# Expert loop of a fused Perceiver kernel: a third buffer for the cast down weights, and down products ahead of up products on TensorE

## Chip, cores and metric

The kernel runs on one core of a Trainium2 chip. The metric is the device time of one execution in microseconds (us); several executions are timed and their median is taken. Profiles come from one execution each.

## What is computed

A two-layer Perceiver over 64 samples with 64 query rows of width 256 and a context of 256 rows: cross attention, self attention and a quantised feed-forward layer, then masked cross attention, self attention with a position bias, and a mixture of experts. Only the last part is touched. Each of the 4096 rows is routed to 4 of 32 experts, and each expert takes its first 256 rows:

```python
h = jax.nn.silu(jnp.einsum('ecd,edi->eci', xe, W1)) * jnp.einsum('ecd,edi->eci', xe, W3)
ye = jnp.einsum('eci,eid->ecd', h, W2)
...
yrows = ye[eid, posc] * gflat[:, None]
out = yrows.reshape(-1, K, D).sum(axis=1)
out = out + jax.nn.silu(X @ sw1.T) * (X @ sw3.T) @ sw2.T
```

Here `xe` is 32 x 256 x 256, W1 and W3 are 32 x 256 x 128 and W2 is 32 x 128 x 256. The weights are bf16; the kernel casts them to fp32 and multiplies in fp32.

## The kernel before

A long pipelined loop over 32 tiles of 128 rows does everything up to the routing; GpSimd scatters the rows to `expert_in`, sorted by expert. Then comes a loop over the experts, written for each engine by `skewed`: in round c an engine runs each of its parts for expert c less the part's lag, in the order in which the parts are listed. An engine runs its instructions in the order written; semaphores tie the engines together. With e the expert of a part, the parts are:

- SyncE (SP): `load_rows` (lag 0) brings the expert's 256 rows into one of two buffers once the turn of e-2 is done; `load_weights` brings W1, W3 and W2 (bf16) into one of two buffers once the casts of e-2 are done.
- TensorE: `expert_turn` (lag 0) transposes the rows into psB, four transposes; `expert_up` (lag 1) multiplies by W1 and W3 into psS (even experts) or psW (odd ones), four products; `expert_down` (lag 2) multiplies the gated activations by W2 into psC, two products. In the trace an fp32 product appears as two matmul passes, so these are 4, 8 and 4 rows per expert. The up products wait for the turned rows (`ex_xT_in`) and the casts (`ex_weights`), the down products for VectorE's last step (`ex_act`, "h").
- ScalarE: copies the turned rows to SBUF (lag 0, line 957), takes the exponential of one half of the up products (lag 1, line 1143), and copies the down products to SBUF, scaled by each row's gate (lag 2, line 1153).
- VectorE: `expert_weights` (lag 0) casts W2 (line 1665) and W1 and W3 (line 1666) to fp32, after waiting for the loads and for the down product of e-2, which frees both fp32 buffers; `expert_up` (lag 1) has four dependent steps, plus one (line 1672), reciprocal (1674), product with the first half (1676), product with the second half (1678).
- GpSimd: `expert_add` (lag 2, line 1254) adds the scaled rows to the output by two indirect DMAs per expert, in turn to `out` and `out_odd`. ScalarE's scaled copy and the adds also wait for the adds of e-2.

After the loop the two outputs are loaded, added (line 1685) and stored.

SBUF is reused: the expert buffers are cut out of areas of the first loop. The profile therefore names them by those: `qk` holds the expert's rows, turned rows, activations and results, `cx` the bf16 weights and the rows' numbers and gates, `cxT` the fp32 weights. Products run through a helper, line 616, and transposes of this loop through line 932. The helper that writes the order is

```python
for c in range(E + max(lag for _, lag in parts)):
    for f, lag in parts:
        x = Tile(c - lag)
        if 0 <= x.c < E:
            f(x)
```

Of the kernel before, what the change touches and what calls it, by code (L numbers as in the profile page):

```python
# [35 lines left out]
P = 128  # L36
S = 64
D = 256
DC = D // P
# [9 lines left out]
EI = 128  # L49
# [133 lines left out]
def build(nc, a):  # L183
# [5 lines left out]
    with ctx:  # L189
# [3 lines left out]
        def sem(name):  # L193
            return ctx.enter_context(nc.semaphore(name))
# [15 lines left out]
        psC = ctx.enter_context(nc.psum_tensor("psC", [P, 2, 512], F32))  # L210
# [205 lines left out]
        late = Area(raw)  # L416
        ex_x, ex_y = late.cut(2, KC, D), late.cut(2, KC, D)
        ex_xT, ex_h = late.cut(2, DC, CAP), late.cut(2, 2, CAP)
        late = Area(cx[:].rearrange("p u k d -> p (u k d)"))
        ex_w13, ex_w2 = late.cut(2, DC, 2 * EI, dt=BF16), late.cut(2, D, dt=BF16)  # L420
        ex_meta = late.cut(E * KC, 2, dt=I32)
        late = Area(cxT[:].rearrange("p u c b k -> p (u c b k)"))
        ex_w13f, ex_w2f = late.cut(2, DC, 2 * EI), late.cut(2, D)

        sum_in = [v[:, n * 2048:(n + 1) * 2048].rearrange("p (m n) -> p m n", m=2)
                  for v, n in ((raw, 0), (raw, 1), (cx[:].rearrange("p u k d -> p (u k d)"), 0),
# [36 lines left out]
        ex_up_ps, ex_exp = Signal(sem("ex_up_ps"), 1), Signal(sem("ex_exp"), 1)  # L463
        ex_act = Chain(sem("ex_act"), ["plus1", "inverse", "silu", "h"])
        ex_down_ps, ex_rows = Signal(sem("ex_down_ps"), 1), Signal(sem("ex_rows"), 1)
# [29 lines left out]
        def skewed(eng, *parts):  # L495
# [6 lines that stand above are left out]
# [112 lines left out]
        def _(pe):  # L614
            def mm(out, lhsT, rhs, first, last, **kw):
                return pe.matmul(out, lhsT, rhs, start=first, stop=last, **kw)  # L616
# [7 lines left out]
            for c in range(DC):  # L624
                ins = mm(psS[:, c * D:(c + 1) * D], diag[:, 2, :], woT_x[:, c, :], True, True)
# [320 lines left out]
            def expert_down(e):  # L946
                p = e.par
                pe.wait_ge(ex_act.sem, ex_act.at(e, "h"))
                for k in range(KC):
                    ins = mm(psC[:, p, k * D:(k + 1) * D], ex_h[:, p, 1, k * P:(k + 1) * P], ex_w2f[:, p, :], True, True)  # L950
                ins.then_inc(ex_down_ps.sem, 1)

            skewed(pe, (expert_turn, 0), (expert_up, 1), (expert_down, 2))

        @block.scalar
        def _(act):
# [306 lines left out]
        def _(dve):  # L1263
# [396 lines left out]
            def expert_weights(e):  # L1660
                p = e.par
                dve.wait_ge(ex_w_in[p], 16 * 3 * (e.c // 2 + 1))
                if e.back(2).exists:
                    dve.wait_ge(ex_down_ps.sem, ex_down_ps.at(e.back(2), 0))
                dve.tensor_copy(ex_w2f[:, p, :], ex_w2[:, p, :])
                dve.tensor_copy(ex_w13f[:, p], ex_w13[:, p]).then_inc(ex_weights.sem, 1)

            def expert_up(e):
# [9 lines left out]
                dve.tensor_tensor(h[:, 1, :], psSW[p][:, CAP:2 * CAP], h[:, 0, :], ALU.mult).then_inc(ex_act.sem, 1)  # L1678

            skewed(dve, (expert_weights, 0), (expert_up, 1))  # L1680


# [72 lines left out]
```

## Time and profile before

| | before |
|---|---|
| median of 3 runs | 3276.22 us (3268.94 to 3280.69) |
| profiled execution, time | 3273.86 us |
| profiled execution, span | 3272.0 us |
| mean granted TensorE clock (1 is 2.4 GHz) | 0.962 |
| TensorE matmul busy | 2891.8 us, 88% |
| VectorE busy | 1934.7 us, 59% |
| ScalarE busy | 1795.7 us, 55% |
| GpSimd busy | 668.8 us, 20% |

Shares of busy time are means over the whole span; the expert loop takes up about its last twentieth, and there other limits hold. The span is the time from the first to the last recorded instruction of the profiled execution. In a timeline, a time in brackets is how long the engine sat idle before the row, and behind the arrow stands what ended that.

### The profile page before, as it was taken

The numbers are of one execution on the slowest core, as the hardware profiler recorded it, in microseconds if no ns is written. First come the engines' busy times: TensorE is split into PE (matmuls) and PEld (weight loads), VectorE is DVE, ScalarE is ACT, GpSimd is POOL, SyncE is SP. The second block draws the span as 40 slices with busy tenths as digits, with TensorE's granted clock in tenths as the row PEclk, the third lists the DMA queues.
The fourth block names the chain that finished last, engine by engine and source line by source line (L and its number), as shares of the span: only waits on it lengthen the run. The fifth ranks groups of instructions, "written<-read, shape, count | busy, mean of one in ns | idle before, by whom it ended". The sixth has DMA issues, their size and how long they took to land.

```text
span 3272.0 us, 65597 instructions
## 1 busy us (share of the span) xinstructions
PE 2891.8 (88%) x23432; PEld 2321.6 (71%) x23432; DVE 1934.7 (59%) x5751; ACT 1795.7 (55%) x4740; POOL 668.8 (20%) x749
## 2 busy tenths in 40 slices
PE   1789999999999999999999999999999999965573
PEld 1567777877787777777777777777777787743452
DVE  2245666666566565666565666666666666663474
ACT  0356666666566565656666655656566666632131
POOL 0001221111222222222011222222221111122363
PEclk9999999999999999999999999999999999986797
DMA  8101111001111111111001111111110001010377
GB/s 284 44 19 44 51 43 36 27 15 36 36 36 37 36 35 35 35 35 33 9 29 34 34 34 34 34 35 34 35 34 30 16 23 34 19 40 3 72 150 213
DMA packets 163813, 152.53 MB, mean 47 GB/s; under 512 B 46281, under 2 KB 156039, under 8 KB 163152
## 3 DMA queue, kind: packets, MB, share of 16 engines
q1 hardware_dynamic: 140528, 122.95, 12.1%
q0 software_dynamic: 19456, 12.19, 2.6%
q10 hardware_dynamic: 3456, 12.58, 1.0%
q8 instruction: 214, 3.51, 0.4%
q14 instruction: 159, 1.30, 0.1%
HBM read 118.72 MB, written 46.86 MB: 51 GB/s over the span
## 4 chain that ended last, share of the span: by engine, by line
PE 79%; DVE 9%; issue 4%; ACT 3%; SPq 2%; POOL 1%; DMA 1%; POOLq 0%; DVEq 0%; ACTq 0%
PE psS L616 21%; PE psW L616 21%; PE psC L616 10%; PE psB L616 8%; PE psD L616 7%; PE psD L847 4%; PE psW L685 4%; DVE qk L1674 2%; DVE qk L1326 1%; ACT hid L1063 1%; PE psC L737 1%; PE psB L737 1%; SPq L506 1%; DVE prTA L1321 1%; PE psB L633 1%
## 5 line engine op out<-in xcount | busy, mean ns | idle before, releaser
L616 PE MATMUL psW<-prTA,cx 128*128 128x256 f32 x2048 | 514.6, 396 | 45.8 <-issue 26.6
L616 PE MATMUL psS<-cxT,qk 128*128 128x256 f32 x2048 | 495.7, 385 | 16.8 <-DVE qk L1326 14.9
L616 PEld LDWEIGHTS psW<-prTA,cx 128*128 128x128 f32 x2048 | 390.3, 195 | 114.6 <-issue 35.1
L616 PEld LDWEIGHTS psS<-cxT,qk 128*128 128x128 f32 x2048 | 372.1, 192 | 76.1 <-issue 18.9
L986 ACT ACTIVATE prA<-psS,smA 128x256 f32<-128x256 f32 x512 | 237.6, 469 | 211.1 <-DVE smA L1331 207.6
L1331 DVE TENSOR_REDUCE smA<-psS 128x2 f32<-128x512 f32 x256 | 176.7, 690 | 286.7 <-PE psS L616 285.3
L1183 POOL TENSOR_TENSOR stB<-stB,neg_half 128x1 f32<-128x1 f32 x128 | 71.0, 555 | 1334.4 <-DVE stB L1306 1063.4
L1086 ACT ACTIVATE prD<-prD,smD 128x256 f32<-128x256 f32 x512 | 253.2, 499 | 23.1 <-DVE smD L1519 22.8
L957 ACT ACTIVATE qk<-psW 128x512 f32<-128x512 f32 x256 | 152.6, 596 | 158.8 <-PE psW L616 138.7
L1519 DVE CUSTOM_DVE_ANT_0 prD<-psD,mask_add 128x256 f32<-128x256 f32 x512 | 190.6, 419 | 81.5 <-issue 81.4
L993 ACT ACTIVATE prA<-prA,smA 128x256 f32<-128x256 f32 x512 | 231.7, 507 | 0.2 <-DVE smA L1336 0.2
L957 ACT ACTIVATE prTA<-psW 128x512 f32<-128x512 f32 x256 | 153.7, 600 | 132.4 <-PE psW L685 132.4
L685 PE MATMUL psW<-ident,prA 128*128 128x128 f32 x1024 | 163.6, 282 | 29.6 <-ACT qk L957 24.4
L616 PE MATMUL psS<-prTA,wkT 64*128 64x128 f32 x1024 | 149.4, 287 | 39.5 <-DVE qk L1326 31.1
L616 PEld LDWEIGHTS psS<-prTA,wkT 64*128 64x128 f32 x1024 | 124.7, 189 | 76.8 <-DVE qk L1326 60.0
L957 ACT ACTIVATE qk<-psS 128x512 f32<-128x512 f32 x128 | 76.5, 598 | 181.0 <-PE psW L616 181.0
L685 PEld LDWEIGHTS psW<-ident,prA 128*128 128x128 f32 x1024 | 110.8, 141 | 81.6 <-issue 71.3
L847 PE MATMUL psD<-ident,prD 128*128 128x128 f32 x1024 | 144.9, 287 | 7.2 <-ACT prD L1086 7.2
L957 ACT ACTIVATE prTD<-psD 128x512 f32<-128x512 f32 x256 | 139.8, 598 | 20.8 <-PE psD L847 20.7
L616 PE MATMUL psW<-prTA,wkT 64*128 64x128 f32 x1024 | 149.4, 287 | 0.0
L616 PE MATMUL psD<-cxTD,qBD 64*128 64x256 f32 x1024 | 145.6, 403 | 3.3 <-ACT zD L957 1.8
L1227 POOL DMA_INDIRECT expert_in<-xnM,put x128 | 129.1, 1008 | 81.9 <-DVE put L1655 51.3
(266 smaller groups left out, 6113.0 us busy)
## 6 DMA issues: line engine op xcount, KB each, us to landing
cx<-in_ctx SPq DMA_DIRECT2D x32, 512.0 KB, 4.9
cxT<-in_ctxT SPq DMA_DIRECT2D x64, 256.0 KB, 5.3
cxD<-in_ctx SPq DMA_DIRECT2D x32, 512.0 KB
cxTD<-in_ctxT SPq DMA_DIRECT2D x64, 256.0 KB
expert_in<-hid ACTq DMA_DIRECT2D x16, 512.0 KB, 6.3
mask<-in_mask SPq DMA_DIRECT2D x64, 128.0 KB, 2.7
qk<-expert_in SPq DMA_DIRECT2D x32, 256.0 KB, 3.6
cx<-in_L_ffn_W SPq DMA_DIRECT2D x96, 64.0 KB, 2.0
```

The costliest lines, as they stand in the source:

```text
L616: return pe.matmul(out, lhsT, rhs, start=first, stop=last, **kw)
L685: ins = pe.transpose(psW[:, (2 * kc + k) * P:(2 * kc + k + 1) * P], prA[:, u % 2, k, kc * P:(kc + 1) * P], ident[:])
L737: ins = pe.transpose(ps[:, g, cs * P:(cs + 1) * P], pr[:, g, cs, :], ident[:])
L847: ins = pe.transpose(psD[:, g, (2 * s + kc) * P:(2 * s + kc + 1) * P], prD[:, g, s, kc * P:(kc + 1) * P], ident[:])
L957: copy = lambda out, in_: act.activation(out, in_, ACT.Copy)
L986: ins = act.activation(prA[:, u % 2, k, :], psS[:, k * CTX:(k + 1) * CTX], ACT.Exp, bias=smA[:, u % 2, 0, k:k + 1], accum_out=smA[:, u % 2 ...
L993: ins = act.activation(prA[:, u % 2, k, :], prA[:, u % 2, k, :], ACT.Copy, scale=smA[:, u % 2, 2, k:k + 1])
L1086: ins = act.activation(pr, pr, ACT.Exp, scale=-1.0, bias=smD[:, 0, r, v:v + 1], accum_out=smD[:, 1, r, v:v + 1])
L1183: pool.tensor_tensor(st[:, at + 1:at + 2], st[:, at:at + 1], neg_half[:], ALU.pow).then_inc(chain.sem, 1)
L1227: pool.indirect_dma_start(out=table, out_offset=bass.IndirectOffsetOnAxis(ap=put[:, t.par, k:k + 1].bitcast(U32), axis=0), in_=src, in_off ...
L1331: dve.tensor_reduce(smA[:, u % 2, 0, :], psS[:].rearrange("p (k n) -> p k n", k=2), AX.X, ALU.max, negate=True).then_inc(neg_max.sem, 1)
L1519: ins = dve.tensor_tensor_reduce(prD[:, g, s, :], psD[:, g, s * CTX:(s + 1) * CTX], mask_add[:, u // 4, :], 1.0, 3.0e38, ALU.add, ALU.min, ...
```

## The change

Three things are edited. The fp32 down weights have three buffers instead of two, taken in turn by the expert's number modulo 3. TensorE's parts are listed as turn (lag 0), down product (lag 2), up products (lag 1). And VectorE's casts wait apart from each other: that of the down weights for the down product of e-3, that of the up weights for the up products of e-2.

```diff
-        ex_w13f, ex_w2f = late.cut(2, DC, 2 * EI), late.cut(2, D)
+        ex_w13f, ex_w2f = late.cut(2, DC, 2 * EI), late.cut(3, D)
...
                 for k in range(KC):
-                    ins = mm(psC[:, p, k * D:(k + 1) * D], ex_h[:, p, 1, k * P:(k + 1) * P], ex_w2f[:, p, :], True, True)
+                    ins = mm(psC[:, p, k * D:(k + 1) * D], ex_h[:, p, 1, k * P:(k + 1) * P], ex_w2f[:, e.c % 3, :], True, True)
                 ins.then_inc(ex_down_ps.sem, 1)
 
-            skewed(pe, (expert_turn, 0), (expert_up, 1), (expert_down, 2))
+            skewed(pe, (expert_turn, 0), (expert_down, 2), (expert_up, 1))
...
                 dve.wait_ge(ex_w_in[p], 16 * 3 * (e.c // 2 + 1))
+                if e.back(3).exists:
+                    dve.wait_ge(ex_down_ps.sem, ex_down_ps.at(e.back(3), 0))
+                dve.tensor_copy(ex_w2f[:, e.c % 3, :], ex_w2[:, p, :])
                 if e.back(2).exists:
-                    dve.wait_ge(ex_down_ps.sem, ex_down_ps.at(e.back(2), 0))
-                dve.tensor_copy(ex_w2f[:, p, :], ex_w2[:, p, :])
+                    dve.wait_ge(ex_up_ps.sem, ex_up_ps.at(e.back(2), 0))
                 dve.tensor_copy(ex_w13f[:, p], ex_w13[:, p]).then_inc(ex_weights.sem, 1)
```

TensorE's instructions in rounds 2 and 3 of the expert loop, as a difference (psB is the turn, psC the down products, psW and psS the up products; the brackets hold the semaphores waited for):

```order
 L932 MATMUL psB<-ident,qk 128x128 [waits ex_in0]
 L932 MATMUL psB<-ident,qk 128x128 x3
+L616 MATMUL psC<-cxT,qk 128x256 [waits ex_act]
+L616 MATMUL psC<-cxT,qk 128x256
 L616 MATMUL psW<-qk,cxT 128x256 [waits ex_weights,ex_xT_in]
 L616 MATMUL psW<-qk,cxT 128x256 x3
-L616 MATMUL psC<-cxT,qk 128x256 [waits ex_act]
-L616 MATMUL psC<-cxT,qk 128x256
 L932 MATMUL psB<-ident,qk 128x128 [waits ex_in1]
 L932 MATMUL psB<-ident,qk 128x128 x3
```

The two down products and their wait for VectorE moved from behind the four up products of the same round to ahead of them.

VectorE's instructions in round 3, before (first the casts of the down and the up weights of expert 3, then the four steps of expert 2):

```order
L1665 CAST cxT<-cx 128x256 [waits ex_down_ps,ex_w_in1]
L1666 CAST cxT<-cx 128x512
L1672 TENSOR_SCALAR qk<-qk 128x256 [waits ex_exp]
L1674 RECIPROCAL qk<-qk 128x256 [waits ex_act]
L1676 TENSOR_TENSOR qk<-psS,qk 128x256 [waits ex_act]
```

and now:

```order
L1665 CAST cxT<-cx 128x256 [waits ex_down_ps,ex_w_in1]
L1668 CAST cxT<-cx 128x512 [waits ex_up_ps]
L1674 TENSOR_SCALAR qk<-qk 128x256 [waits ex_exp]
L1676 RECIPROCAL qk<-qk 128x256 [waits ex_act]
L1678 TENSOR_TENSOR qk<-psS,qk 128x256 [waits ex_act]
```

The order is the same, two lines further down in the file; the wait on `ex_down_ps` now counts one down product fewer, and the second cast has a wait of its own on `ex_up_ps`. SyncE's and ScalarE's instructions are unchanged, as are GpSimd's in this loop.

## Rows read from the trace of the kernel before

**Rows 1.** The page, its first line.

```profile
span 3272.0 us, 65597 instructions
```

**Rows 2.** Windows: length, busy PE, PEld, DVE, ACT, POOL, then PEclk, DMA share, GB/s.

```profile
3140.00:3160.00 20.00, 14.83 (x68) 10.74 (x66) 14.39 (x26) 6.84 (x16) 12.88 (x9) 1.00 0.80 149
```

**Rows 3.** Timeline of one period: start, us, engine, line, output<-inputs, passes [idle <-releaser].

```profile
3141.08 0.42 DVE L1678 TENSOR_TENSOR qk<-psW,qk 128x256 f32<-128x256 f32 x1
...
3141.56 1.13 PE L616 MATMUL psC<-cxT,qk 128*128 128x256 f32 x4 [0.85 <-DVE qk L1678]
...
3142.80 0.29 DVE L1665 CAST cxT<-cx 128x256 f32<-128x256 bf16 x1 [1.29 <-PE psC L616]
...
3143.34 0.29 DVE L1672 TENSOR_SCALAR qk<-qk 128x256 f32<-128x256 f32 x1
...
3143.57 1.97 PE L616 MATMUL psW<-qk,cxT 128*128 128x256 f32 x8 [0.44 <-DVE cxT L1666]
...
3145.57 0.38 ACT L1143 ACTIVATE qk<-psW 128x256 f32<-128x256 f32 x1 [1.52 <-PE psW L616]
3145.69 1.54 POOL L1254 DMA_INDIRECT out_odd<-qk,cx  x1 [0.30 <-issue]
3145.91 0.42 DVE L1678 TENSOR_TENSOR qk<-psS,qk 128x256 f32<-128x256 f32 x1
...
3146.38 1.13 PE L616 MATMUL psC<-cxT,qk 128*128 128x256 f32 x4 [0.85 <-DVE qk L1678]
...
3147.35 0.60 PE L932 MATMUL psB<-ident,qk 128*128 128x128 f32 x4
```

**Rows 4.** Chain of waits: down products, first and last of 29 (start, us, what).

```profile
3083.37 1.15 PE psC L616 x4
...
3218.76 1.15 PE psC L616 x4
```

**Rows 5.** Timeline at the start of the expert stage.

```profile
3072.65 0.38 ACT L1143 ACTIVATE qk<-psS 128x256 f32<-128x256 f32 x1 [1.84 <-PE psS L616]
...
3073.07 0.29 DVE L1672 TENSOR_SCALAR qk<-qk 128x256 f32<-128x256 f32 x1 [18.57 <-ACT qk L1143]
...
3074.83 1.11 PE L932 MATMUL psB<-ident,qk 128*128 128x128 f32 x4 [2.22 <-DMA qk<-expert_in]
...
3075.65 0.42 DVE L1678 TENSOR_TENSOR qk<-psS,qk 128x256 f32<-128x256 f32 x1
3075.74 3.06 PE L616 MATMUL psW<-qk,cxT 128*128 128x256 f32 x8
```

**Rows 6.** Timeline of TensorE there, in two short stretches: five passes, and two.

```profile
3075.74 2.34 PE L616 MATMUL psW<-qk,cxT 128*128 128x256 f32 x5
...
3075.74 1.06 PE L616 MATMUL psW<-qk,cxT 128*128 128x256 f32 x2
```

**Rows 7.** TensorE in stretches of 2 us: length, busy, PEclk, DMA share, GB/s.

```profile
3074.00:3076.00 2.00, 1.17 (x5) 0.67 0.74 204
3076.00:3078.00 2.00, 2.00 (x6) 0.50 0.89 259
3078.00:3080.00 2.00, 2.00 (x12) 0.97 0.07 24
...
3226.00:3228.00 2.00, 1.13 (x4) 1.00 0.03 3
3228.00:3230.00 2.00, 0.00 (x0) 0.57 0.57 66
```

**Rows 8.** Timeline at the end of the expert stage.

```profile
3226.30 0.42 DVE L1678 TENSOR_TENSOR qk<-psW,qk 128x256 f32<-128x256 f32 x1
...
3226.78 1.13 PE L616 MATMUL psC<-cxT,qk 128*128 128x256 f32 x4 [2.07 <-DVE qk L1678]
...
3227.95 0.84 ACT L1153 ACTIVATE qk<-psC,cx 128x256 f32<-128x256 f32 x2 [2.36 <-PE psC L616]
3229.75 1.54 POOL L1254 DMA_INDIRECT out_odd<-qk,cx  x1 [0.30 <-issue]
```

## The prediction

> **What bounds the kernel now.** I read the page first, then the stage in stretches of 20 us, then the timeline of one period in the middle of the expert stage, then the two ends of the stage. The profiled execution spans 3272.0 us [rows 1] and is timed at 3273.86 us. Both edits touch only the last stage before the final sums: the loop over 32 experts, from about 3068 to 3235 us. There TensorE's granted clock is 1.00 and the DMA engines are busy 0.80 of the time [rows 2].
>
> One period of the loop [rows 3] reads: VectorE ends its last product for one expert (L1678) at 3141.08 + 0.42 = 3141.50. TensorE's down products start at 3141.56 and last 1.13. Only then does VectorE start the casts of the next weights (L1665, at 3142.80, after 1.29 us of idling on "PE psC"), 0.54 us later the four steps of the next expert (L1672), and these end at 3145.91 + 0.42 = 3146.33, 2.99 us after L1672 began. The sum is 0.05 + 1.13 + 0.11 + 0.54 + 2.99 = 4.82 us. The chain of waits confirms it over the whole stage: the down products start at 3083.37 and, 28 experts later, at 3218.76 [rows 4], which is 4.835 us each. The up products (psW, 3143.57 to 3145.54) lie beside VectorE's steps and end in time for the exponential at 3145.57, which is used only in the next period. They cost nothing now, because TensorE issues them ahead of the down product that waits for VectorE.
>
> **The change, edit by edit.**
> Third buffer for the cast down weights: the wait of L1665 goes back from the down product of expert e-2 to that of e-3, long done, and the cast of the up weights now waits for the up product of e-2, done before VectorE's steps of e-2 began. Both casts can start as soon as VectorE ends L1678. That takes down product, signal and casts (0.05 + 1.13 + 0.11 + 0.54 = 1.83 us) out of VectorE's loop. The instructions are the same in number and shape, the loads on SP's queue wait for the same signals, and no DMA is added.
>
> TensorE's order: the down products of e-2 now stand ahead of the up products of e-1. They wait for VectorE's last step of e-2. So the up products of e-1, which wait for nothing late themselves, are queued behind it. Behind them wait ScalarE's exponential of e-1 and VectorE's four steps of e-1, and behind these the next down product. What lay side by side becomes one chain, with a single expert in it at a time. The next turn still runs directly behind the up products, in the shadow of VectorE. Only the casts fill the new gap of VectorE, 0.54 us in over 3 us; if they were gone nothing would change. On ScalarE the scaled copy of psC now comes after the exponential it is queued behind, some 2 us later than its data, with GpSimd's adds behind it; these need 2 x (1.54 + 0.30) = 3.68 us per expert [rows 3], less than any period below, so that costs nothing but perhaps at the end.
>
> The new period at full clock, term by term: signal to TensorE 0.05; the products: four passes take 1.13, eight 1.97, so 0.21 for each more, and twelve in a row take 1.13 + 8 x 0.21 = 2.81; to ScalarE 0.03 (3145.54 to 3145.57); the exponential 0.38 [rows 3]; to VectorE 0.04 (3072.65 + 0.38 to 3073.07 [rows 5]); the four steps 2.99. Sum **6.30 us**.
>
> The clock is the cost that the steady rows do not show. Now TensorE is idle 0.85 us ahead of the down products and 0.44 ahead of the up products (3143.57 less the turn's end: the turn starts 0.97 after the down products and lasts 0.60 [rows 3], so to 3143.13). In the new order its only pause is one long one: 0.03 + 0.38 + 0.04 + 2.99 + 0.05, less some 0.44 for the turn, about 3.0 us in each period. The start of the stage shows such a pause: 2.22 us of idling ahead of the turn at 3074.83 [rows 5], and in the windows of 2 us the granted clock is 0.67 and then 0.50 (1.2 GHz), back at 0.97 for 3078 to 3080 [rows 7], which puts its return at 3078.12, 3.29 us after the work resumed. At the end a pause of 2.07 us [rows 8] left the clock at 1.00 until after 3228 [rows 7], so a pause of this size does not bring it down each time; 3.0 us is longer than both.
>
> At the low clock five passes take 2.34 us and two 1.06 [rows 6], so 0.427 for each more, and twelve take 2.34 + 7 x 0.427 = 5.33. The period is then 5.33 + 3.49 = **8.82 us**. These are the ends. In between, with the return as the rows show it, 3.29 us into the work: 7.7 passes at low clock, 4.3 x 0.21 = 0.90 for the others and 0.17 for the last one's tail, 4.36 together, and a period of 7.85. I take three of four periods so and one at 8.82, because the return is seen once only and can come after a block's end: **8.09 us**. I take the middle and not the full clock because rows 5 and 7 show this block of work, turn and products after a pause, falling and returning.
>
> The sum. Expert 0's four steps end at 3075.65 + 0.42 = 3076.07 [rows 5], before and after. The last expert's end at 3226.30 + 0.42 = 3226.72 [rows 8]. Between them lie 31 intervals, 150.65 us. Now they take 31 x 8.09 = 250.8, which adds 100.1. Behind that point, the last expert's adds started at 3229.75 because GpSimd had a backlog [rows 8]; without one they follow the copy 0.28 us behind (0.05 + 1.13 + 0.04 + 0.84 + 0.28 = 2.34 us instead of 3.03; with products at low clock about 3.2). That is between -0.7 and +0.2; I take -0.3. Sum: 3273.9 + 100.1 - 0.3 = **3374 us**. The profiled execution lies 2 us under the median of the runs, 3276.22, which is within their spread.
>
> **A rule against the rows.** If transposes hold and raise the clock as products do, the turn shortens the pause. The Trainium skill (TensorE: Matmul & The Clock Gate, Part 4: PE-mode transpose) says that a transpose does not count as activity for the clock in the way a product does. By that rule the pause is 3.5 us instead of 3.0 and the return later, which would favour the rival of the low clock, 3397 us. The rows speak rather against it, since 0.91 us of the 3.29 before the return were transposes (3074.83 to 3075.74).
>
> **Rivals.**
> *The clock holds at 1.00.* For it: the pause of 2.07 us that did no harm at once. Against: rows 5 and 7. Time: 31 x 6.30 = 195.3, so +44.7 - 0.7: 3318 us. Chance 0.14.
> *The clock stays low throughout.* For it: in a longer period TensorE works less of the time than in any stretch of this stage. Against: it returned within 3.3 us of work, and a block at low clock lasts over 5 us. Time: 31 x 8.82 = 273.4, so +122.8 + 0.2: 3397 us. Chance 0.13.
> *Faster, because VectorE is freed.* If the up products of e-1 were done before the down product of e-2 starts, VectorE's loop would hold casts and steps alone, 3.53 us, and GpSimd's 3.68 us or the DMA engines (0.80 of 4.83, 3.86 us) would set the period. That is 30 x (4.83 - 3.8) = 31 us less: 3243 us. It decides where the 3.3 us of products and exponential no longer lie behind VectorE's last step; the sign turns where what lies outside the four steps falls below the present 1.83. TensorE's order as printed puts the down product first, and the trace shows no product of TensorE passing another. Chance 0.03.
> *Nothing changes*, because some other wait held both orders alike: 3274 us, chance 0.01.
>
> **Numbers.** The forecast has 0.69, its own range 3350 to 3390 (from 7.85 in every period, with some kept at full clock, to nearly all late). The range 3345 to 3400 adds the low clock and leaves out 0.18. A measurement of this kernel tells a change from none at about 0.3%, 10 us. Faster 0.03, same 0.01, slower 0.96.
>
> **What would show it.** The down products should start 0.05 us after VectorE's last step, the up products follow without a gap, and L1674 (the old L1672) should wait for ScalarE's exponential in every period, with "PE psC" gone from the casts. The period should be between 7.8 and 8.9, the granted clock of the stage near 0.7, GpSimd idle over 4 us per expert. A period of 6.3 at clock 1.00 means that the clock was mis-sized; one under 4.8 means that the chain of up product behind down product is wrong.

## The result and the profile after

The changed kernel takes 3390.41 us (median of 4 runs, 3383.12 to 3394.59) against 3275.73 us of the kernel before on the same chip: 1.0349 times as long, 95% interval 1.0322 to 1.0376. It is slower by about 115 us; the forecast was 3374 us. The page of the profiled execution:

```profile
span 3385.9 us, 65596 instructions
...
PEclk9999999999999999999999999999999999766666
```

The span grew from 3272.0 [rows 1] to 3385.9 us, by 113.9. Each digit of the granted clock stands for a slice of 84.6 us. The last four slices, from 3047 us on, hold the expert loop and the final sums; they are at 6 tenths. The slices just ahead of them are low in both kernels: 0.61 from 2963 to 3047 us here, and 0.60 in the same stretch before. One period of the loop, from the timeline:

```profile
3143.92 0.42 DVE L1680 TENSOR_TENSOR qk<-psS,qk 128x256 f32<-128x256 f32 x1
...
3144.26 0.28 DVE L1665 CAST cxT<-cx 128x256 f32<-128x256 bf16 x1
...
3144.39 1.86 PE L616 MATMUL psC<-cxT,qk 128*128 128x256 f32 x4 [2.84 <-DVE qk L1680]
...
3146.05 2.89 PE L616 MATMUL psW<-qk,cxT 128*128 128x256 f32 x8
...
3148.78 0.60 PE L932 MATMUL psB<-ident,qk 128*128 128x128 f32 x4
3148.97 0.38 ACT L1143 ACTIVATE qk<-psW 128x256 f32<-128x256 f32 x1 [6.45 <-PE psW L616]
3149.26 0.83 ACT L1153 ACTIVATE qk<-psC,cx 128x256 f32<-128x256 f32 x2
3149.39 0.29 DVE L1674 TENSOR_SCALAR qk<-qk 128x256 f32<-128x256 f32 x1 [4.52 <-ACT qk L1143]
...
...
3152.44 0.80 PE L616 MATMUL psC<-cxT,qk 128*128 128x256 f32 x1 [3.07 <-DVE qk L1680]
```

This is the chain that was forecast. VectorE ends its four steps at 3144.34 (L1680, the old L1678), the down products start at 3144.39, the up products follow them, the exponential starts at 3148.97, and VectorE's next steps at 3149.39, after 4.52 us of idling. The casts (L1665, and L1668 at 3144.46) now begin at once and lie in that gap; before they stood between the down products and the steps [rows 3]. ScalarE's scaled copy L1153 comes at 3149.26, queued behind the exponential. The waits of the stage between 3080 and 3320 us (total, times, longest):

```profile
DVE qk L1674 <- ACT qk L1143: 141.3, 29, 5.5
ACT qk L1143 <- PE psS L616: 102.3, 14, 7.4
...
PE psC L616 <- DVE qk L1680: 82.4, 28, 3.1
```

Between 3084 and 3219 us of the kernel before, the casts waited like this:

```profile
DVE cxT L1665 <- PE psC L616: 36.2, 28, 1.3
```

All these waits of VectorE on "PE psC" are gone. In their place VectorE waits for the exponential, 141.3 us in 29 periods. ScalarE's waits on the up products were there before, 42.8 us in 28, and are now 196.5 us in 29. The period, from the chain of waits (start, us, what):

```profile
3124.62 1.76 DVE qk L1676
...
3132.67 1.76 DVE qk L1676
...
3135.40 2.08 PE psC L616 x4
3137.47 3.43 PE psS L616 x8
...
3141.67 1.76 DVE qk L1676
```

From one reciprocal (L1676) to the next: 8.05 us and 9.00 us. The first three intervals of the loop are 8.05, 7.74 and 6.37 us; from the fourth on the pair repeats without a break to the end. The clock in stretches of 2 us of TensorE, over one and a half periods, as in [rows 7]:

```profile
3140.00:3142.00 2.00, 1.56 (x7) 0.69 0.00 0
3142.00:3144.00 2.00, 0.00 (x0) 1.00 0.42 131
3144.00:3146.00 2.00, 1.61 (x4) 0.66 0.62 69
3146.00:3148.00 2.00, 2.00 (x6) 0.50 1.00 150
3148.00:3150.00 2.00, 1.38 (x8) 0.98 0.04 11
3150.00:3152.00 2.00, 0.00 (x0) 0.87 0.43 131
```

The clock is at 1.00 from 3142 to 3144, where TensorE does nothing, falls as the products begin (0.66, then 0.50) and comes back when they are nearly done (0.98). That is the period of 8.05 us. In the next pause the clock falls before the products start (0.87 from 3150 to 3152), and it is 0.50 throughout the products from 3152.44 to 3157.73; that is the period of 9.00 us. From the fourth interval on it goes so in turn: the pauses are at 0.83 to 1.00 and the products at 0.61 or 0.50. Most of the full clock is spent on the pause and most of the work runs at the low clock.

**Where the 113.9 us are.** The two ends of the loop after:

```profile
3070.07 1.97 PE L932 MATMUL psB<-ident,qk 128*128 128x128 f32 x8 [16.96 <-DMA qk<-expert_in]
...
3071.87 3.78 PE L616 MATMUL psS<-qk,cxT 128*128 128x256 f32 x8
...
3078.67 0.42 DVE L1680 TENSOR_TENSOR qk<-psS,qk 128x256 f32<-128x256 f32 x1
```

```profile
3339.45 0.42 DVE L1680 TENSOR_TENSOR qk<-psW,qk 128x256 f32<-128x256 f32 x1
...
3343.16 1.54 POOL L1254 DMA_INDIRECT out_odd<-qk,cx  x1 [1.73 <-ACT qk L1153]
```

The first turn starts at 3070.07 instead of 3068.21: 1.86 us from the long loop before, which the change does not touch. Expert 0's four steps end at 3079.09, 9.02 us later instead of 7.86 (3068.21 to 3076.07): +1.2, since its up products took 3.78 us at a clock that came back later than in the run before (there 2.60). The order up to that point is the same in both kernels. From there to expert 31's last step at 3339.87 it is 260.78 us, instead of 150.65: **+110.1**, 8.41 us for each of 31 intervals. The last adds start 3.29 us behind that instead of 3.03, and with the final sums the rest takes 0.8 us longer.

### The profile page after: what moved, and what is told of

Read it like the earlier page. It is cut to its first block, busy times and chain, and to the rows that moved or that the text cites. A ratio compares the mean times of both kernels' runs of the same rounds, so it can differ in the third digit from the quotient of the medians.

```text
span 3385.9 us, 65596 instructions
## 1 busy us (share of the span) xinstructions
PE 2950.0 (87%) x23432; PEld 2370.5 (70%) x23432; DVE 1934.2 (57%) x5751; ACT 1791.5 (53%) x4740; POOL 668.4 (20%) x749
## 4 chain that ended last, share of the span: by engine, by line
PE 80%; DVE 8%; issue 4%; ACT 4%; SPq 1%; POOL 1%; DMA 1%; POOLq 0%; ACTq 0%; DVEq 0%
PE psS L616 22%; PE psW L616 21%; PE psC L616 11%; PE psB L616 8%; PE psD L616 6%; PE psD L847 4%; PE psW L685 4%; DVE qk L1676 2%; DVE qk L1326 1%; ACT hid L1063 1%; PE psC L737 1%; PE psB L737 1%; SPq L506 1%; DVE prTA L1321 1%; PE psB L633 1%
```

## Experiments

Times are medians; the ratio is to the kernel before on the same chip, with its 95% interval. "Period" is the mean over the 31 intervals between the starts of VectorE's reciprocals in the profiled execution (before 4.86, the whole change 8.41).

| run | us | ratio | period, us | clock in the loop |
|---|---|---|---|---|
| whole change | 3390.4 | 1.0349 (1.0322 to 1.0376) | 8.41 | 0.67 to 0.83 |
| buffer only | 3246.6 | 0.9907 (0.9886 to 0.9928) | 3.90 | 0.95 to 1.00 |
| order only | 3384.8 | 1.0329 (1.0308 to 1.0351) | 8.34 | 0.67 to 0.91 |
| change + 8 products | 3328.0 | 1.0159 (1.0138 to 1.0179) | 6.45 | 1.00 |
| change + 16 transposes | 3331.7 | 1.0167 (1.0145 to 1.0190) | 6.41 | 0.99 to 1.00 |
| change + 3 products | 3345.7 | 1.0216 (1.0198 to 1.0234) | 6.96 | 0.83 to 1.00 |
| buffer only, again | 3245.3 | 0.9917 (0.9900 to 0.9935) | 3.84 | 1.00 |
| four result buffers | 3242.3 | 0.9908 (0.9892 to 0.9924) | 3.68 | 1.00 |
| late cast | 3256.6 | 0.9937 (0.9918 to 0.9955) | 4.24 | 0.93 to 1.00 |
| late cast, again | 3261.2 | 0.9939 (0.9926 to 0.9952) | 4.24 | 0.91 to 1.00 |
| late cast, early loads | 3253.3 | 0.9919 (0.9904 to 0.9934) | 3.96 | 0.98 to 1.00 |

The clocks are the lowest and the highest of the five stretches of 20 us from 3080 to 3180 us. In the kernel before they are all 1.00.

### One half of the change at a time

The buffer only: the change with one line put back.

```diff
-            skewed(pe, (expert_turn, 0), (expert_down, 2), (expert_up, 1))
+            skewed(pe, (expert_turn, 0), (expert_up, 1), (expert_down, 2))
```

> Only the third buffer and the split waits of the casts; TensorE's order stays turn, up products, down products. Theory (the loss is the order alone; the waits are a gain by themselves): VectorE's loop loses 0.05 + 1.13 + 0.11 us, the period falls from 4.83 to between 3.7 (GpSimd's two adds) and 3.9 (DMA engines), so some 3243 us, 0.990 of before, clock 1.00 in the stage, and the casts no longer wait for psC. Rival (the third buffer or its waits cost something, or another wait holds the loop at 4.8): 3270 us or more.

The order only is the reverse: that line alone is changed in the kernel before.

> Only TensorE's order is changed to turn, down products, up products; two buffers and the wait for the down product of e-2 stay. Theory (one chain of down products, up products, exponential and four steps; the casts run beside the up products and exponential): the same period as the whole change, 8.4 us, and 3390 us, 1.035 of before, within 5 us of it. Rival (the third buffer takes part in the loss, or the buffer's gain is merely outweighed): a time clearly apart from 3390 us, 3350 or 3420.

Measured: 3246.6 us and 3384.8 us. The third buffer with its split waits gains some 30 us by itself. The order alone gives the loss of the whole change: their times are 3384.8 and 3390.4 us, and the intervals of the two ratios overlap. VectorE in the run with the order only:

```profile
3150.28 1.75 DVE L1674 RECIPROCAL qk<-qk 128x256 f32<-128x256 f32 x1
...
3155.19 0.29 DVE L1665 CAST cxT<-cx 128x256 f32<-128x256 bf16 x1 [2.24 <-PE psC L616]
3155.40 0.42 DVE L1666 CAST cxT<-cx 128x512 f32<-128x512 bf16 x1
3158.95 0.29 DVE L1672 TENSOR_SCALAR qk<-qk 128x256 f32<-128x256 f32 x1 [3.13 <-ACT qk L1143]
3159.28 1.75 DVE L1674 RECIPROCAL qk<-qk 128x256 f32<-128x256 f32 x1
```

The casts wait 2.24 us for psC again and start late, at 3155.19, and it does not matter: they end at 3155.82, over 3 us before the exponential lets the next steps begin. The interval between the reciprocals is 9.00 us, as in the whole change. In the new order the third buffer is worth nothing, because what it takes out of VectorE's loop is not the loop any more.

In the run with the buffer only VectorE hardly waits. The two longest waits of any engine from 3090 to 3180 us, VectorE's own, and a window of 20 us:

```profile
ACT qk L1153 <- DMA out_x<-qk,cx: 28.5, 12, 2.8
ACT qk L1153 <- DMA out_odd<-qk,cx: 23.9, 11, 2.9
...
DVE qk L1674 <- ACT qk L1143: 5.4, 12, 0.9
```

```profile
3140.00:3160.00 20.00, 16.90 (x82) 13.33 (x83) 18.47 (x33) 8.34 (x21) 15.60 (x10) 1.00 0.97 188
```

The idling is now ScalarE's, on the landing of the adds of e-2, and the DMA engines are busy 0.97 of the time, against 0.80 in [rows 2].

### The clock

The whole change, with work added in TensorE's pause and nowhere else:

```diff
+            def fill(e):
+                for n in range(8):
+                    mm(psD[:, 0, 0:P], ident[:], ident[:], True, True)
+
-            skewed(pe, (expert_turn, 0), (expert_down, 2), (expert_up, 1))
+            skewed(pe, (expert_turn, 0), (fill, 0), (expert_down, 2), (expert_up, 1))
```

> The whole change, and behind each turn 8 products of the identity with itself into psD, which nobody reads (16 passes of 128 columns, some 1.75 us at full clock): TensorE has more work, all of it in its pause of 3.0 us, and the chain is as it is. Theory (over half of the loss is the granted clock that falls in the pause): the clock stays at or near 1.00, the period falls to about 6.4 us, and the time to about 3390 - 63 = 3327 us. Rival (the clock is not what costs, or the added work gets in the way): 3390 us or more.

The same with 16 transposes, `pe.transpose(psD[:, 0, 0:P], ident[:], ident[:])`:

> As the run with the fill of products, but with 16 transposes of the identity instead (the same number of passes and columns). Theory by this kernel's rows (a transpose holds the clock as a product does): the same time as with products, about 3327 us. Rival (transposes do not count for the clock): the period stays near 8.4 us or longer, 3390 us or more, with a clock near 0.7.

And with 3 products instead of 8:

> The whole change with only 3 products of the identity behind each turn (6 passes, some 0.65 us at full clock), so that the pause shrinks from 3.0 to some 2.4 us. Theory (it is how little TensorE does around its pause that brings the clock down, so a smaller fill helps in part): between 3328 us (fill of 8) and 3390 us (none), I take 3350, with periods at full clock and longer ones side by side. Rival (only a full fill helps, or any fill at all does): 3390 us, or 3328 us.

Measured: 3328.0, 3331.7 and 3345.7 us. The timeline with 8 products, and its window of 20 us:

```profile
3160.20 0.60 PE L932 MATMUL psB<-ident,qk 128*128 128x128 f32 x4
...
3160.64 1.95 PE L616 MATMUL psD<-ident 128*128 128x128 f32 x16
...
3163.87 1.13 PE L616 MATMUL psC<-cxT,qk 128*128 128x256 f32 x4 [1.28 <-DVE qk L1684]
...
3164.84 1.89 PE L616 MATMUL psS<-qk,cxT 128*128 128x256 f32 x8
```

```profile
3140.00:3160.00 20.00, 16.14 (x102) 14.36 (x101) 10.30 (x18) 4.80 (x12) 9.24 (x6) 1.00 0.65 114
```

The added passes (psD) run in the pause and end before VectorE does. Down and up products take 1.13 and 1.89 us, where in the period shown above they take 1.86 and 2.89 (the third and fourth row of the timeline). All periods but the last are 6.36 to 6.37 us and the clock is 1.00. More work makes the kernel 62 us faster. The fill does nothing for the chain but keep the clock up, so these 62 us are the clock's. The window and the fill with transposes:

```profile
3140.00:3160.00 20.00, 16.04 (x102) 14.13 (x102) 10.29 (x18) 4.80 (x12) 9.40 (x7) 1.00 0.66 113
```

```profile
3161.07 1.91 PE L955 MATMUL psD<-ident 128*128 128x128 f32 x16
3164.30 1.13 PE L616 MATMUL psC<-cxT,qk 128*128 128x256 f32 x4 [1.32 <-DVE qk L1684]
```

The same as with products: the clock is 1.00, the down products in 1.13 us. So an fp32 transpose keeps the clock up in this kernel as a product does. The prediction weighed what the Trainium skill says (TensorE: Matmul & The Clock Gate, Part 4: PE-mode transpose), that a transpose does not count as activity for the clock in the way a product does. This trace does not agree for the transposes of this loop: 0.99 to 1.00 with 16 of them in the pause, against 0.67 to 0.83 without.

With 3 products the clock falls in some periods only. Here the columns are again those of [rows 2]:

```profile
3134.00:3136.00 2.00, 0.00 (x0) 0.00 (x0) 1.93 (x4) 0.19 (x1) 1.70 (x2) 0.91 0.45 131
3136.00:3138.00 2.00, 1.94 (x5) 1.58 (x6) 0.54 (x3) 0.00 (x0) 1.36 (x1) 0.50 0.75 100
3138.00:3140.00 2.00, 2.00 (x8) 1.70 (x7) 0.00 (x0) 0.00 (x0) 0.00 (x0) 0.73 0.78 129
3140.00:3160.00 20.00, 12.79 (x75) 11.06 (x74) 10.36 (x19) 5.28 (x14) 9.25 (x6) 1.00 0.60 106
```

From 3134 to 3140 it goes through 0.91, 0.50 and 0.73, and in the following 20 us it is 1.00. Of the 31 periods in this run 20 are 6.36 or 6.37 us, ten lie between 7.8 and 8.1, and the last is 9.0. Apart from the last, each is near the period at full clock or near the mixed one of 8.05, and the fill changes how many are which.

### What is left of the good half

Late cast: two fp32 buffers as before, the order as before, and the casts split. The cast of the up weights waits for the up products of e-2 and stands ahead of the steps; that of the down weights has a part of its own behind them, with a semaphore of its own for TensorE and the loads.

```diff
-            skewed(dve, (expert_weights, 0), (expert_up, 1))
+            skewed(dve, (expert_weights, 0), (expert_up, 1), (expert_down_weights, 0))
...
-                    sp.wait_ge(ex_weights.sem, ex_weights.at(e.back(2), 0))
+                    sp.wait_ge(ex_weights2.sem, ex_weights2.at(e.back(2), 0))
```

> TensorE's order as before and two buffers for the down weights, but VectorE casts them in a part of its own behind the four steps of the round; the cast of the up weights waits for the up products of e-2. Theory (what was worth something in the change is that no cast waits for the down product of e-2 ahead of the four steps; the third buffer as such is not needed): 3247 us as with the buffer only, 0.991 of before. Rival (the third buffer is needed, since the late cast now delays the next round): between 3255 and 3276 us.

> The kernel with the buffer and the split waits only, again, as the base on this chip for the runs with late cast and with four result buffers: 3247 us, 0.991 of before.

Measured on one chip: 3256.6 and 3245.3 us. My theory of equal times does not fit the profile (period 4.24 against 3.84), and the time lies in the rival's range, though the intervals of the ratios overlap. So I tried the loads: three bf16 buffers for the down weights, so that the up weights' loads wait only for the up cast. The diff is against the late cast.

```diff
-                    sp.wait_ge(ex_weights2.sem, ex_weights2.at(e.back(2), 0))
+                    sp.wait_ge(ex_weights.sem, ex_weights.at(e.back(2), 0))
...
+                if e.back(3).exists:
+                    sp.wait_ge(ex_weights2.sem, ex_weights2.at(e.back(3), 0))
+                sp.dma_start(ex_w2[:, e.c % 3], a["L1_ffn_W2"][bass.ts(e.c, EI), :]).then_inc(ex_w_in[p], 16)
```

> The late cast of the down weights (two fp32 buffers), but three bf16 buffers for them, so that the loads of the next up weights need only the cast of the up weights of e-2 and the load of the down weights the cast of e-3. In the run with the late cast the period was 4.24 us, with 9 us of 90 of VectorE and 16 of TensorE idle on loads. Theory (the late cast itself costs nothing; it released the bf16 buffers later and so delayed the loads on SP's queue): 3246 us, 0.991, period 3.9 us, no waits for the weights' loads. Rival (the cast behind the four steps costs by its place on VectorE): 3256 us, 0.994, period near 4.2.

> The late cast again, as it was, on the same chip as the run with early loads: 3256 us, 0.994 of before, period near 4.2 us with waits for loads.

Measured: 3253.3 and 3261.2 us, periods 3.96 and 4.24 us. The waits on loads of the late cast, 3090 to 3180 us:

```profile
PE psB L932 <- DMA qk<-expert_in: 16.4, 18, 2.0
...
DVE cxT L1666 <- DMA cx<-in_L_ffn_W: 10.7, 12, 2.2
```

With early loads both rows are gone, and the largest waits are those of the buffer only:

```profile
ACT qk L1156 <- DMA out_x<-qk,cx: 28.4, 12, 2.9
ACT qk L1156 <- DMA out_odd<-qk,cx: 24.6, 11, 3.5
```

So the late cast costs mainly through SP's queue: the load of the weights waits for a cast that comes one part later, and the next rows queue behind it. Both profiles of the late cast have a period of 4.24 us, and the one with early loads has 3.96, against 3.84 and 3.90 for the buffer only, so little is left for the place of the cast on VectorE. A part of what the late cast lost is the clock's, which was at 0.91 and 0.93 in one stretch of its two profiles; how much was not measured. The times point the same way but do not show it: the intervals of the ratios, 0.9919 (0.9904 to 0.9934) and 0.9939 (0.9926 to 0.9952), overlap, and 3253.3 us lies nearer to the 3256 of the rival than to the 3246 of the theory.

Last, four result buffers on top of the buffer only, to free ScalarE:

```diff
-                if e.back(2).exists:
-                    act.wait_ge(ex_added[e.c % ADDERS], added(e.back(2)))
+                if e.back(4).exists:
+                    act.wait_ge(ex_added[e.c % ADDERS], added(e.back(4)))
+                y = ex_y if e.c % 4 < 2 else ex_y2
```

> The kernel with the third buffer and the old order, and four buffers for the scaled results instead of two, so that ScalarE waits for the adds of e-4 and not of e-2. In the run with the buffer only, ScalarE sat idle for 52 us of 90 on those adds. Theory (the period of 3.90 us is set by this loop of copy, adds and their landing): it falls to GpSimd's 3.7 us, 6 us less, some 3241 us. Rival (DMA engines, busy 0.95 to 1.00 there, or the adds themselves, which still wait for those of e-2): 3247 us, no change, only ScalarE's idle time moves to GpSimd.

Measured: 3242.3 us, beside 3245.3 for the base; the intervals overlap, so a gain is not shown. The window and the end of the loop:

```profile
3140.00:3160.00 20.00, 18.71 (x94) 14.83 (x92) 19.41 (x33) 9.87 (x23) 16.11 (x12) 1.00 1.03 200
```

```profile
3187.78 0.84 ACT L1155 ACTIVATE cx<-psC,cx 128x256 f32<-128x256 f32 x2 [2.73 <-PE psC L617]
...
3191.54 1.54 POOL L1257 DMA_INDIRECT out_x<-cx  x1 [0.30 <-issue]
...
3197.08 1.54 POOL L1257 DMA_INDIRECT out_odd<-cx  x1 [0.30 <-issue]
```

The compute side did speed up, to 3.68 us per expert, but GpSimd falls behind, and the DMA engines are at 1.03: ScalarE's last copy ends at 3188.62, and GpSimd's last four adds start from 3191.54 to 3197.08. Its 64 adds start from 3077.50 to 3197.08, one each 1.90 us, and in the base from 3077.26 to 3199.47, one each 1.94. Two of them with nothing to wait for would take 2 x 1.84 = 3.68 us per expert. From its first add to its last GpSimd waits only 2.5 us in total for adds to land, so it is its own rate of issuing them that now sets the end. This version, at 3242 us, and the buffer only, at 3245 to 3247, are both some 1% faster than the kernel before, and faster than the change.

## Why the prediction was right, and where it was off

- **The chain** was right. At full clock 6.30 us were forecast and 6.36 to 6.37 measured (with the fill); 0.05 of the difference is in the twelve passes, 2.86 us from 3163.87 to 3166.73 instead of 2.81. The run with the order only shows that the order makes the whole loss.
- **The third buffer costed at nothing in the new order, hidden in VectorE's gap:** right, shown by the order only.
- **The clock falls in part:** right in kind, and it is the larger part of the loss. 31 x (6.37 - 4.86) is 47 us of chain, and 3390.4 - 3328.0 is 62 us of clock.
- **The period of 8.09 us** was mis-sized; it measured 8.41, which is 10.0 of the 14 us that the forecast (span 3371.8 us) lay below the measured span. It is also why 3390.4 us lies 0.4 us above the forecast's own range of 3350 to 3390, though inside the wider one of 3345 to 3400. Two sizes in it were off. The two kinds of period are 8.05 and 8.99 us and not 7.85 and 8.82, since the twelve passes and their start take longer at low clock: 2.08 + 3.43 = 5.51 us against 5.33 + 0.05. And they come one to one instead of three to one. With the measured lengths, three to one would give 8.29. Three to one was a guess, and no run showed it. The return 3.29 us into the work was read from one place. In windows of half a microsecond, the clock of the shorter period falls only at about 3144.7, after the products have begun at 3144.39, and returns at about 3148.1, so some 3.7 us into the work; in the longer one it falls at about 3151.5, ahead of the products at 3152.44, and returns after their end.
- **The length of the pause as the reason:** only in part. The prediction argued that 3.0 us is longer than the pauses it had seen. But the pause of 3.07 us that ends at 3094.95 left the clock at 1.00 through the products behind it (the interval of 6.37 us), and pauses of the same 3.07 us later in the loop did not. Why it fell in one and not in the other these runs do not show.
- The other 4 us: 1.9 from the loop before, 1.2 from the clock of expert 0's products, and 1.0 from the end, where I took -0.3 and +0.8 came.
- **Clock held, 3318 us:** did not happen by itself; made to happen with the fill it gave 3328. **Clock low throughout, 3397 us:** did not happen, though about half of the periods ran their products so. The rule on transposes would have favoured it, and the fill with transposes speaks against that rule.
- **Faster, 3243 us:** this was the rival with up products ahead of the blocked down products. The buffer only is that kernel, and it measured 3246.6 us with a period of 3.90 us, just above the two bounds named, 3.68 for GpSimd and 3.86 for the DMA engines; its repetition had 3.84, between them.

## What to carry to other kernels

On an engine that runs in order, putting the product that waits for the latest result ahead of one that is ready joins two loops into one chain: write down the period as a sum along the chain for both orders before choosing, and here the sum outside VectorE's steps went from 1.83 to 3.38 us at full clock. Judge the two halves of a change apart, and do not simply add them: alone the freed buffer was worth 30 us and the order cost 107, yet together they cost 115 and not 77, because the new order hides what the buffer gains. Where a reorder gathers TensorE's short pauses into one long one, price the products that follow at both clock levels; if the pause cannot be removed, products whose result nobody reads can be worth more than they cost.

## What the runs showed of the hardware

From the fourth interval on the granted clock was at 0.83 to 1.00 in every pause and at 0.50 to 0.61 in the down and up products behind it, so that a mean clock near 0.70 hid products that ran mostly at low clock. Sixteen fp32 transposes in the pause kept it at 0.99 to 1.00 as eight products kept it at 1.00. And with the period near 3.7 to 3.9 us the DMA engines reached 0.97 to 1.03 of their time at 188 to 200 GB/s, while in the kernel before the final sums (3240 to 3272 us) moved 357 GB/s at a share of 0.92.
